# A short break for GpSimd behind each block's four scatters of the source sort

## The chip, the core and the metric

One core of a Trainium2 chip. The metric is the device time of one execution in microseconds, as the median over several runs. Engines are named as in the profile: PE is TensorE, DVE is VectorE, ACT is ScalarE, POOL is GpSimd, SP is the engine whose queue starts most of the loads. L638 is line 638 of the kernel.

## What is computed

Four graph layers on 100000 nodes of 128 features and 50000 edges (sources `src`, destinations `dst`, sorted by destination). Cut to what matters here:

```python
edge_index = stack([src, dst])
x = layernorm(x + L0(x, edge_index))     # two mean-aggregating convolutions
x = layernorm(x + L1(x, edge_index))     # four of them
x = layernorm(x + L2(x, src, dst, w))    # attention; here edges are grouped by src
x = layernorm(x + L3(x, edge_index, attr))   # attention grouped by dst
```

In L2 the sums run over the source: `num = segment_sum(ev * feat[dst], src)`. The edges come sorted by `dst`, so for this one layer the kernel needs the same edges sorted by `src`.

## The kernel before

**Stages.** First come tables and the sort; then eight rounds, each a walk over the edges (gather rows, sum by segment on DVE, scatter the sums) interleaved with dense work on units of 1024 nodes; last an out stage. The rounds begin when DVE raises `tables_done`, after the second table, which is built from the sorted list.

**The sort.** The edges stand in 98 blocks of 512 (4 columns of 128); two blocks are a pair, so there are 49 pairs. The source is sorted by two digits, one pass for each: digits of 512 values in pass 1, of 264 in pass 2. Each pass first counts (a loop over all blocks in which DVE writes one-hot matrices, L1370, and PE adds them up, L771), then places. Placing a block, for each of its four columns: PE brings the running ranks (L780, L786, L789), DVE picks each edge's place out of them (L1393) and writes the next column's one-hot matrix (L1379). After the four, DVE waits until the scatters that last used this slot have landed (`rec_out[q]`, two slots q = 0 and 1), copies the four columns of places into `place_idx[q]` (L1403) and the records into `rec_rows[q]` (L1404), and raises `slot_ready[q]`.

**POOL in the sort.** A loop over the 49 pairs (L633) with the two slots in its body (L634): it waits for `slot_ready[q]` (L635), and issues four indirect DMAs (L638), each of which scatters 128 records of 16 bytes to their places in DRAM (`rec_dram`). The DMA raises `rec_out[q]` when it lands. Nothing stands between the last scatter of one block and the wait for the next. At the end of a pass SP waits for all landings and loads the list again (L511 to L515).

**The same in the rounds.** There POOL issues four gathers (L658) or four scatters (L667) for a block, and behind each four a `pause` (L644 to L647): a memset of the small tile `rest`, which raises `paused`, and a wait of POOL itself for that semaphore. `PAUSES` counts them within a round, and `first_pause` is the number of those before a round.

ACT zeroes the two arrays of sums by DMA (`agg<-zeros`) in the first part of the sort.

Of the kernel before, what the change touches and what calls it, by code (L numbers as in the profile page):

```python
# [65 lines left out]
def gnn_kernel(nc, io, out):  # L66
# [12 lines left out]
    PAIRS = BLOCKS // 2  # L79
# [53 lines left out]
    with ExitStack() as ctx:  # L133
        def sb(name, shape, dt=F32):
            return ctx.enter_context(nc.sbuf_tensor(name, shape, dt))
# [4 lines left out]
        def sem(name):  # L140
            return ctx.enter_context(nc.semaphore(name))
# [126 lines left out]
        rest = sb("rest", [P, 8])  # L268
# [29 lines left out]
        paused = sem("paused")  # L298
# [110 lines left out]
        def order(r):  # L409
            return 1 if ROUNDS[r][0] == GAT else 0  # L410
# [59 lines left out]
        def _(sp):  # L470
# [14 lines left out]
            for r in range(NR):  # L485
                _, _, _, _, _, wl, wr, b = ROUNDS[r]
                if wl is not None:
                    load(w_l[r][:], wl)
                    load(w_r[r][:], wr)
                load(b_rep[:, r, :], b.to_broadcast([3, P]))  # L490
# [38 lines left out]
            attr_v = attr_dram.rearrange("(b k p) f -> b p k f", k=CPB, p=P)  # L529
            for r in range(NR):  # L530
                kind, tail, h_of, res_of, _, _, _, _ = ROUNDS[r]
                if r > 0:
                    for s in range(2):
# [79 lines left out]
        def _(pool):  # L613
# [15 lines left out]
            pool.affine_select(out=rest_ones[:], in_=rest_ones[:], compare_op=ALU.is_ge, fill=0.0, base=0,  # L629
                               pattern=[[-1, P]], channel_multiplier=1).then_inc(prep_pool, 1)  # L630

            for n in range(2):
                with pool.Fori(0, PAIRS) as i:  # L633
                    for q in range(2):  # L634
                        pool.wait_ge(slot_ready[q], n * PAIRS + i + 2)  # L635
                        pool.sem_inc(pool_turn, 1)
                        for k in range(CPB):
                            pool.indirect_dma_start(rec_dram[n], bass.IndirectOffsetOnAxis(place_idx[q][:, k:k + 1], 0),  # L638
                                                    rec_rows[q][:, k, :], None).then_inc(rec_out[q], 16)
            pool.wait_ge(tables_done, 1)  # L640
            pool.wait_ge(zeroed, ZERO_DMAS * 16)
            PAUSES = 4 * PAIRS - 2

            def pause(n):  # L644

                pool.memset(rest[:], 0.0).then_inc(paused, 1)
                pool.wait_ge(paused, n + 1)  # L647

            for r in range(NR):
                kind, _, h_of, _, _, _, _, _ = ROUNDS[r]  # L650
                first_pause = r * PAUSES
                if r > 0:
                    for s in range(2):
                        pool.wait_ge(stored[s], stored.at(r, 0))

                def gathers(q, r=r, kind=kind, h_of=h_of):
                    for k in range(CPB):
                        pool.indirect_dma_start(gath[q][:, k, :], None, h_of,  # L658
                                                bass.IndirectOffsetOnAxis(g_idx[q][:, k:k + 1], 0)).then_inc(gathered[q], 16)
                    if kind == TR:  # L660
                        for k in range(CPB):
                            pool.indirect_dma_start(gath_d[q][:, k, :], None, h_of,
                                                    bass.IndirectOffsetOnAxis(g_idx[q][:, CPB + k:CPB + k + 1], 0)).then_inc(gathered_d[q], 16)

                def scatters(q, r=r):
                    for k in range(CPB):
                        pool.indirect_dma_start(agg[order(r)], bass.IndirectOffsetOnAxis(s_idx[q][:, k:k + 1], 0), y_rows[q][:, k, :],  # L667
                                                None, bounds_check=N - 1, oob_is_err=False).then_inc(scattered[q], 16)

                def next_gathers(q, n, r=r):  # L670
                    pool.wait_ge(gt_ready[q], gt_ready.at(r, n - 1))
                    pool.wait_ge(gidx_ready[q], gidx_ready.at(r, n))
                    pool.sem_inc(pool_turn, 1)
                    gathers(q)

                def next_scatters(q, n, r=r):
                    pool.wait_ge(sidx_ready[q], sidx_ready.at(r, n))
                    pool.wait_ge(y_ready[q], y_ready.at(r, n))
                    pool.sem_inc(pool_turn, 1)
                    scatters(q)  # L680

                for q in range(2):

                    pool.wait_ge(gidx_ready[q], gidx_ready.at(r, 1))
                    gathers(q)
                if kind in STAGGERED:
                    for q in range(2):
                        next_gathers(q, 2)
                        pause(first_pause + q)
                    with pool.Fori(0, PAIRS - 2) as i:  # L690
                        for q in range(2):
                            next_scatters(q, i + 1)
                            pause(i * 4 + (first_pause + 2 + 2 * q))
                            next_gathers(q, i + 3)
                            pause(i * 4 + (first_pause + 3 + 2 * q))
                    for n in (PAIRS - 1, PAIRS):
                        for q in range(2):
                            next_scatters(q, n)
                            pause(first_pause + PAUSES - 4 + 2 * (n - PAIRS + 1) + q)
                    continue  # L700
                for q in range(2):
                    next_gathers(q, 2)
                    pause(first_pause + q)
                with pool.Fori(0, PAIRS - 2) as i:
                    for q in range(2):
                        next_scatters(q, i + 1)
                        pause(i * 4 + (first_pause + 2 + q))
                    for q in range(2):
                        next_gathers(q, i + 3)
                        pause(i * 4 + (first_pause + 4 + q))  # L710
                for n in (PAIRS - 1, PAIRS):
                    for q in range(2):
                        next_scatters(q, n)
                        pause(first_pause + PAUSES - 4 + 2 * (n - PAIRS + 1) + q)

# [263 lines left out]
        def _(act):  # L979
# [16 lines left out]

            for r in range(NR):
                kind, tail, _, _, h_to, _, _, _ = ROUNDS[r]
                h_to_roomy = roomy[{0: "node_a", 1: "node_x", 5: "node_b", 6: "node_x"}.get(r, "node_a")]
                act.wait_ge(keep_in, 16 * len([x for x in keep_loads if x <= r]))  # L1000
# [810 lines left out]
```

## Time and profile before

| | us |
|---|---|
| median of 3 runs | 13744.05 |
| lowest and highest | 13719.92 and 13744.11 |
| the profiled execution | 13742.03 |
| its span, first to last instruction | 13740.0 |

| engine | busy us | share of the span |
|---|---|---|
| PE | 8636.4 | 63% |
| DVE | 7413.6 | 54% |
| ACT | 4911.8 | 36% |
| POOL | 7611.2 | 55% |

The shares are means over stages with different limits. The sort lies between 205.5 us (first scatter) and 1331.6 us (last scatter) of the span. To read POOL's rows: a DMA_INDIRECT is busy while POOL makes the transfer's descriptors, the transfer itself follows; "idle before" in brackets is the time for which POOL stood still ahead of an instruction, and behind the arrow what ended it. "issue" is time in which the engine waited for nothing that the profile shows.

### The profile page before, as it was taken

To read this page: it belongs to the slowest core of one execution; us is meant where nothing else is said; L and a number is where in the kernel's file an instruction comes from. 1 tells how busy PE (TensorE), PEld (TensorE's weight loads), DVE (VectorE), ACT (ScalarE), POOL (GpSimd) and SP (SyncE) were. 2 spreads that over 40 slices of the span, in tenths; PEclk is the share of its full clock that TensorE was granted. 3 is DMA by queue.
4 is the path that set the end of the run, shared out by engine and by line. 5 is a ranking of instruction groups with operands and counts; after the bars stand their busy time and mean duration, and the time that the engine had idled before them with its cause. 6 is when DMAs were issued, how large, how long until landed. Compare 5 with 4: busy or idle time off the path is not lost. (4 is left out here: it accounts for less than half of the span.)

```text
span 13740.0 us, 225346 instructions
## 1 busy us (share of the span) xinstructions
PE 8636.4 (63%) x38502; PEld 5954.0 (43%) x38503; DVE 7413.6 (54%) x21148; ACT 4911.8 (36%) x11502; POOL 7611.2 (55%) x9015
## 2 busy tenths in 40 slices
PE   6764666666656656666566666444544468888855
PEld 2121455455544444454444555333333334444444
DVE  7765455577732222222222555688888855555566
ACT  0000222366632222222222444455555522222267
POOL 2756666566656666666666666433433356666500
PEclk9865667666666767666776776666666678888866
DMA  7000555566645545554554666433333333333367
GB/s 310 2 4 21 157 172 169 156 207 207 200 150 169 166 146 175 170 164 155 172 166 153 214 212 208 144 124 119 117 125 120 116 110 119 112 115 112 104 221 248
DMA packets 1169328, 2072.18 MB, mean 151 GB/s; under 512 B 283837, under 2 KB 292600, under 8 KB 1156370
## 3 DMA queue, kind: packets, MB, share of 16 engines
q1 hardware_dynamic: 662400, 1128.29, 26.6%
q10 hardware_dynamic: 268534, 564.37, 10.8%
q0 software_dynamic: 238336, 378.92, 9.9%
q14 instruction: 42, 0.34, 0.0%
q8 instruction: 16, 0.26, 0.0%
HBM read 1358.91 MB, written 773.68 MB: 155 GB/s over the span
## 5 line engine op out<-in xcount | busy, mean ns | idle before, releaser
L667 POOL DMA_INDIRECT agg<-y_rows,s_idx x3136 | 3187.5, 1016 | 2717.8 <-issue 1149.3
L923 PE MATMUL o_bank<-w_r,h_t 128*128 128x128 f32 x12544 | 2548.1, 366 | 0.0
L923 PEld LDWEIGHTS o_bank<-w_r,h_t 128*128 128x128 f32 x12544 | 2173.9, 261 | 528.2 <-issue 527.4
L1080 ACT ACTIVATE h_t<-ht_bank 128x512 f32<-128x512 f32 (+1 forms) x1568 | 886.8, 593 | 3279.0 <-PE ht_bank L914 3112.0
L1648 DVE TENSOR_TENSOR total<-o_bank,agg_in 128x512 f32<-128x512 f32 (+1 forms) x1568 | 1032.7, 686 | 1812.4 <-DMA agg_in<-agg 1236.2
L920 PE MATMUL o_bank<-b_parts,ones_parts 3*128 3x512 bf16 (+1 forms) x1568 | 778.8, 497 | 1274.9 <-ACT h_t L1080 1034.4
L658 POOL DMA_INDIRECT gath<-node_a,g_idx x1176 | 1134.7, 965 | 639.1 <-issue 292.3
L817 PE MATMUL edge_bank<-ident,gath 128*128 128x128 f32 x2352 | 554.2, 382 | 1406.3 <-DMA gath<-node_a,g_idx 555.4
L914 PE MATMUL ht_bank<-ident,h_in 128*128 128x128 f32 x6272 | 1196.0, 353 | 375.0 <-issue 274.8
L1447 DVE COPY g_idx<-idx 128x8 int32 (+1 forms) x784 | 156.1, 199 | 2197.7 <-DMA gath<-node_a,g_idx 945.2
L914 PEld LDWEIGHTS ht_bank<-ident,h_in 128*128 128x128 f32 x6272 | 1011.6, 187 | 588.8 <-issue 503.1
L658 POOL DMA_INDIRECT gath<-node_x,g_idx x784 | 782.7, 998 | 749.8 <-PE edge_bank L865 281.1
L638 POOL DMA_INDIRECT rec_dram<-rec_rows,place_idx x784 | 752.3, 960 | 576.5 <-DVE rec_rows L1404 360.3
L658 POOL DMA_INDIRECT gath<-node_b,g_idx x784 | 795.3, 1014 | 451.4 <-issue 186.8
L817 PEld LDWEIGHTS edge_bank<-ident,gath 128*128 128x128 f32 x2352 | 373.3, 192 | 1536.4 <-DMA gath<-node_a,g_idx 609.7
L1007 ACT ACTIVATE y_rows<-edge_bank,inv 128x128 f32<-128x128 f32 x2352 | 659.8, 372 | 1011.4 <-PE edge_bank L825 951.1
L825 PE MATMUL edge_bank<-w_l,run 128*128 128x128 f32 x4704 | 817.5, 339 | 278.7 <-DVE run L1464 277.4
L825 PEld LDWEIGHTS edge_bank<-w_l,run 128*128 128x128 f32 x4704 | 748.6, 247 | 337.2 <-issue 268.3
L920 PEld LDWEIGHTS o_bank<-b_parts,ones_parts 3*128 3x128 bf16 (+1 forms) x1568 | 148.7, 95 | 1628.2 <-ACT h_t L1080 1286.1
L1464 DVE TENSOR_TENSOR_SCAN run<-keep,run,edge_bank 128x512 f32<-128x512 f32 (+1 forms) x588 | 751.7, 1278 | 122.7 <-issue 66.3
L1147 ACT ACTIVATE h_out<-t,small 128x128 f32 (+1 forms) x1584 | 652.2, 482 | 324.7 <-DVE small L1637 173.7
L1174 ACT ACT_TABLE_LOAD x100 | 128.3, 1283 | 1376.3 <-DMA keep<-keep_dram 1329.3
(269 smaller groups left out, 14977.6 us busy)
## 6 DMA issues: line engine op xcount, KB each, us to landing
agg_in<-agg SPq DMA_DIRECT2D x1560, 256.0 KB
node_a<-h_out ACTq DMA_DIRECT2D x780, 256.0 KB
h_in<-node_a SPq DMA_DIRECT2D x780, 256.0 KB
node_x<-h_out ACTq DMA_DIRECT2D x392, 256.0 KB
node_b<-h_out ACTq DMA_DIRECT2D x392, 256.0 KB
h_in<-node_x SPq DMA_DIRECT2D x390, 256.0 KB
h_in<-node_b SPq DMA_DIRECT2D x390, 256.0 KB
agg<-zeros ACTq DMA_DIRECT2D x96, 1024.0 KB
```

What stands on the lines that cost most here:

```text
L638: pool.indirect_dma_start(rec_dram[n], bass.IndirectOffsetOnAxis(place_idx[q][:, k:k + 1], 0), rec_rows[q][:, k, :], None).then_inc(rec_ou ...
L658: pool.indirect_dma_start(gath[q][:, k, :], None, h_of, bass.IndirectOffsetOnAxis(g_idx[q][:, k:k + 1], 0)).then_inc(gathered[q], 16)
L667: pool.indirect_dma_start(agg[order(r)], bass.IndirectOffsetOnAxis(s_idx[q][:, k:k + 1], 0), y_rows[q][:, k, :], None, bounds_check=N - 1, ...
L817: last = pe.transpose(pe_bank[q][:, k * P:(k + 1) * P], gath[q][:, k, :], ident[:])
L825: last = pe.matmul(pe_bank[2 + q][:, k * P:(k + 1) * P], run[q][:, k * P:(k + 1) * P], w_l[r][:], start=True, stop=True, skip_group_check= ...
L914: last = pe.transpose(ht_bank[s][:, j * P:j * P + p], h_in[s][0:p, j, :], ident[0:p, 0:p])
L920: pe.matmul(o_bank[s][0:p, :], ones_parts[:, 0:p], b_parts[:, r, :].unsqueeze(1).to_broadcast([3, RPP, P]), start=True, stop=False, skip_g ...
L923: last = pe.matmul(o_bank[s][0:p, j * P:(j + 1) * P], h_t[s][:, j, 0:p], w_r[r][:], start=False, stop=j == RPP - 1, skip_group_check=True)
L1007: last = act.activation(y_rows[q][:, k, :], pe_bank[2 + q][:, k * P:(k + 1) * P], ACT.Copy, scale=inv[:, bass.ds(block_of(i, q, r), 1), k])
L1080: act.activation(h_t[s][:, :, 0:p], ht_bank[s][:].rearrange("p (j n) -> p j n", j=RPP)[:, :, 0:p], ACT.Copy).then_inc(ht_ready[s], 1)
L1464: dve.tensor_tensor_scan(run[q][:], keep_of(i, q), pe_bank[q][:], run[1 - q][:, BLOCK - 1:BLOCK], ALU.mult, ALU.add).then_inc(run_ready[q], 1)
L1648: dve.tensor_tensor(flat(total[s], p), o_bank[s][0:p, :], flat(agg_in[s], p), ALU.add).then_inc(sum_ready[s], 1)
```

## The change

The function `pause` is moved ahead of the sort, and the sort's loop calls it behind the four scatters of each block. The 196 raises of `paused` that this makes come before those of the rounds, so the rounds' numbers start from SORT_PAUSES.

```diff
+            PAUSES = 4 * PAIRS - 2
+            SORT_PAUSES = 4 * PAIRS
+
+            def pause(n):
+
+                pool.memset(rest[:], 0.0).then_inc(paused, 1)
+                pool.wait_ge(paused, n + 1)
+
             for n in range(2):
                 with pool.Fori(0, PAIRS) as i:
                     for q in range(2):
...
                         for k in range(CPB):
                             pool.indirect_dma_start(rec_dram[n], bass.IndirectOffsetOnAxis(place_idx[q][:, k:k + 1], 0),
                                                     rec_rows[q][:, k, :], None).then_inc(rec_out[q], 16)
+                        pause(i * 2 + (n * 2 * PAIRS + q))
             pool.wait_ge(tables_done, 1)
             pool.wait_ge(zeroed, ZERO_DMAS * 16)
-            PAUSES = 4 * PAIRS - 2
-
-            def pause(n):
-
-                pool.memset(rest[:], 0.0).then_inc(paused, 1)
-                pool.wait_ge(paused, n + 1)
-
             for r in range(NR):
                 kind, _, h_of, _, _, _, _, _ = ROUNDS[r]
-                first_pause = r * PAUSES
+                first_pause = SORT_PAUSES + r * PAUSES
```

## Rows read from the trace of the kernel before

**Rows 1.** Busy tenths in 40 slices of the span, ScalarE.

```profile
ACT  0000222366632222222222444455555522222267
```

**Rows 2.** Stages of the sort: busy us and count by engine, PEclk, DMA share, GB/s.

```profile
205.00:318.00 113.00, 70.58 (x232) 18.63 (x231) 79.99 (x272) 0.00 (x0) 73.90 (x77) 0.91 0.93 364
318.00:705.00 387.00, 288.85 (x918) 76.93 (x918) 310.49 (x1069) 0.00 (x0) 290.81 (x303) 0.87 0.03 2
...
833.00:1333.00 500.00, 280.63 (x1161) 106.05 (x1161) 289.96 (x1355) 0.00 (x0) 375.95 (x392) 0.56 0.03 2
1333.00:1378.00 45.00, 2.70 (x15) 2.42 (x16) 7.18 (x19) 1.12 (x1) 0.10 (x1) 0.50 0.47 178
```

**Rows 3.** Waits of 318 to 705 us: total us, times, longest us.

```profile
POOL rec_dram L638 <- issue: 87.0, 272, 1.7
DVE place_idx L1403 <- DMA rec_dram<-rec_rows,place_idx: 34.8, 51, 1.8
...
POOL rec_dram L638 <- DVE rec_rows L1404: 9.4, 31, 0.3
```

**Rows 4.** Waits of pass 2, 833 to 1333 us.

```profile
DVE place_idx L1403 <- DMA rec_dram<-rec_rows,place_idx: 146.5, 96, 2.4
POOL rec_dram L638 <- DVE rec_rows L1404: 128.5, 52, 113.0
```

**Rows 5.** Waits of 205 to 318 us.

```profile
POOL rec_dram L638 <- DVE rec_rows L1404: 221.7, 18, 201.7
...
DVE place_idx L1403 <- DMA rec_dram<-rec_rows,place_idx: 21.5, 17, 3.0
```

**Rows 6.** By line: ns min/median/max; the scatters, and L1379 in 318 to 705 us.

```profile
L638 POOL DMA_INDIRECT rec_dram<-rec_rows,place_idx x784: 952/958/1131, 205.5 to 1331.6; - x196
L1379 DVE TENSOR_SCALAR keep<-keep x306: 341/349/592, 317.9 to 704.2; 128x512 bf16<-128x512 f16 x153
```

**Rows 7.** Timeline of POOL in the sort and behind it: start us, us, instruction.

```profile
217.38 0.96 POOL L638 DMA_INDIRECT rec_dram<-rec_rows,place_idx  x1 [1.90 <-DVE rec_rows L1404]
...
229.20 0.96 POOL L638 DMA_INDIRECT rec_dram<-rec_rows,place_idx  x1 [1.88 <-DVE rec_rows L1404]
...
1002.65 0.96 POOL L638 DMA_INDIRECT rec_dram<-rec_rows,place_idx  x1 [0.30 <-DVE rec_rows L1404]
1003.91 0.96 POOL L638 DMA_INDIRECT rec_dram<-rec_rows,place_idx  x1 [0.31 <-issue]
...
1007.70 0.96 POOL L638 DMA_INDIRECT rec_dram<-rec_rows,place_idx  x1 [0.30 <-issue]
...
1377.90 0.97 POOL L658 DMA_INDIRECT gath<-in_x_dram,g_idx  x1 [45.32 <-DVE g_idx L1440]
```

**Rows 8.** The memsets of the rounds' pauses by line: ns min/median/max.

```profile
L646 POOL MEMSET rest<- x1552: 118/141/170, 1394.5 to 13096.2; 128x8 f32 x194
```

**Rows 9.** Timeline of POOL around pauses of three rounds.

```profile
8003.12 0.12 POOL L646 MEMSET rest<- 128x8 f32 x1
8004.08 0.95 POOL L658 DMA_INDIRECT gath<-node_a,g_idx  x1 [0.84 <-POOL rest L646]
...
8008.77 0.13 POOL L646 MEMSET rest<- 128x8 f32 x1
8010.15 1.03 POOL L667 DMA_INDIRECT agg<-y_rows,s_idx  x1 [1.25 <-issue]
...
8015.04 0.14 POOL L646 MEMSET rest<- 128x8 f32 x1
8016.08 0.98 POOL L667 DMA_INDIRECT agg<-y_rows,s_idx  x1 [0.90 <-POOL rest L646]
...
3010.09 1.03 POOL L667 DMA_INDIRECT agg<-y_rows,s_idx  x1 [1.37 <-issue]
...
9535.34 0.12 POOL L646 MEMSET rest<- 128x8 f32 x1
9536.41 1.03 POOL L667 DMA_INDIRECT agg<-y_rows,s_idx  x1 [0.95 <-POOL rest L646]
```

## The prediction

> **What bounds the kernel now.** The change touches only the stretch in which the edges are sorted by source, so I read the views in this order: the slices of the whole span, the busy times by stage, the waits inside each stage, the timeline of GpSimd (POOL) in it, and last the same timeline in the rounds, where the break that is to be added already exists.
>
> In the slices ScalarE is idle for the first four fortieths [rows 1]: the rounds have not begun. The last scatter of the sort starts at 1331.6 us [rows 6], and the first gather of the rounds at 1377.90 us, after an idle of 45.32 us that ends on a copy of VectorE [rows 7]. That copy follows the tables of the sorted list, so nothing of the rounds runs beside the sort. What the sort takes longer is paid in full. The profile's own chain does not show this, as it only follows the last out stage back.
>
> By stage [rows 2]: the sort from 318 to 705 us keeps POOL busy 290.81 of 387 us, and the second pass 375.95 of 500 us. These are 303 and 392 scatters. One scatter takes 0.958 us (952 to 1131 ns, 784 of them) [rows 6], and 0.30 us lie between one and the next whether a new block begins or not [rows 7]. That makes 1.263 us a scatter and 5.05 us a block of four: in the timeline 1002.65 to 1007.70.
>
> Is that 0.30 us a wait for somebody? In the waits of 318 to 705 us POOL waits for VectorE's list of rows (L1404) 31 times for 9.4 us in all, 0.30 us each, no more than the gap that has no releaser (272 times, 87.0 us, 0.32 us) [rows 3]. The other direction has real waits: VectorE stands 34.8 us (51 times) and in the second pass 146.5 us (96 times) until a scatter has landed and its list can be overwritten [rows 3, 4]. So POOL's own issue sets the pace from 318 us to the end of pass 1 and through pass 2, apart from the 113.0 us before pass 2, in which the counting loop runs [rows 4].
>
> From 205 to 318 us it is otherwise. There the zeroing fills the DMA engines (share 0.93, against 0.03 later) [rows 2], VectorE waits up to 3.0 us for landings, and POOL waits for VectorE: 221.7 us in 18 waits, of which 201.7 is the start [rows 5]. A pair of blocks there takes 11.82 us, 217.38 to 229.20 [rows 7], against 10.10 later.
>
> **The change part by part.**
>
> It adds 196 breaks, one behind each block's four scatters: a memset of 128x8 and a wait of POOL for that memset. Queued behind the wait is the next block's wait for its slot and its four scatters; who waits for those is VectorE, for a free slot, and at a pass's end SP, which loads the sorted list. The memset alone takes 0.141 us (118 to 170 ns over 1552) [rows 8], but the price is the whole gap from the last scatter's end to the next one's start, against 0.30 us now. The rounds show it where nothing else was late; a memset starts as the DMA instruction ahead of it ends:
>
> - from gather to gather inside a loop body 8003.12 to 8004.08, 0.96 us; from scatter to scatter 8015.04 to 8016.08, 1.04 us [rows 9]. The sort's scatters have no bounds check, as the gathers have none, so I take 0.97 us: 0.67 us added.
> - over the loop's back edge 8008.77 to 8010.15, 1.38 us, and in another stretch 1.48 us (the idle of 1.37 us and the memset) [rows 9]. The same gather-to-scatter step without a back edge is 9535.34 to 9536.41, 1.07 us. The back edge therefore costs 0.31 to 0.41 us more, which in the sort is now hidden under the running scatters and behind a wait is not. 0.97 + 0.33 = 1.30 us: 1.00 us added.
>
> How many count: pass 1 has 98 blocks, of which 19 (77 scatters) lie before 318 us [rows 2]; the other 79 boundaries and the 97 of pass 2 are POOL's own, 176. Half are inside the body, half are back edges: 88 x 0.67 + 88 x 1.00 = 147 us. The last break of each pass stands behind the last scatter and delays none.
>
> The 19 early boundaries: with breaks a pair asks POOL for 8 x 0.958 + 6 x 0.30 + 0.97 + 1.30 = 11.73 us, and it takes 11.82 now. The landings hide nearly all; without that cover it would be 19 x 0.83 = 16 us. I take 2 us.
>
> Moving the function and the offset SORT_PAUSES in the rounds' thresholds change constants only; the rounds' waits and their instructions stay the same: nothing.
>
> What is late next: the block grows from 5.05 to 5.88 us on average. VectorE is busy 310.49 of 387 us in pass 1, 4.1 us a block, and 289.96 of 500 in pass 2 [rows 2]; both fit. The landings then come long before the slot is wanted.
>
> A rule that speaks against this reading: the Trainium skill, "SBUF — State Buffer", Who interferes with whom, says that GpSimd and a VectorE instruction in a 2-port mode block each other entirely, by order of issue. By it the stretches of scatters could be holding VectorE or be held by it, a break would give time back, and the sum would be that of the second rival below. This trace speaks against it for POOL: its scatters take 952 ns at the least and 958 in the median [rows 6].
>
> Sum: 13742.0 us is the profiled execution (span 13740.0 and 2 us around it); 13742 + 147 + 2 = 13891 us. The median of the runs shown is 13744, so the same sum from there is 2 us more, which is nothing beside their spread of 24.
>
> Bounds of the sum: with 0.96 and 1.27 us for the two gaps, 88 x 0.66 + 88 x 0.97 = 143; a few breaks may fall together with the rare gaps of up to 1.7 us that POOL shows anyway [rows 3], and take 5 us less: 138, or 13880. With 1.04 and 1.48: 88 x 0.74 + 88 x 1.18 = 169, and 16 for the early blocks: 185, or 13927.
>
> **The rivals.**
>
> - The break is hidden: what releases POOL is not its own issue but the list from VectorE, and the break only fills a wait. For it: VectorE's copies are named as releaser in 31 gaps of pass 1. Against it: those gaps are no longer than the others, and VectorE waits for POOL's landings, not the reverse. Time 13744 us. It decides only if POOL's idle in front of a block exceeds 0.97 us, which it does before 318 us alone.
> - Faster: VectorE paces the sort, and POOL's unbroken stream holds VectorE back on the shared path. For it: the one-hot instruction L1379 takes 0.349 us in the median and up to 0.592 in pass 1 [rows 6], so something delays single ones by 0.24 us. If a break freed one such in each block and VectorE were the bound, 196 x 0.24 = 47 us would come back: 13695 us. It decides from the point where VectorE has no idle left in a block; it now waits for landings 34.8 us in pass 1 and 146.5 in pass 2 [rows 3, 4], so this is unlikely.
> - TensorE takes over in pass 1: with fewer matmuls a microsecond its granted clock, 0.87 there and 0.56 in the less busy pass 2 [rows 2], could fall to 0.5 (1.2 GHz). Its busy time of 288.85 us would stretch to at most 288.85 x 0.87 / 0.5 = 503 us, while 76 blocks at 5.88 us give it 447: 56 us more, 13947 us. Against: busy time over-counts overlapping matmuls, and a TensorE bound needs nearly all of pass 1 at the lower level.
> - The break is dearer than in the rounds: each also meets a gap of the 1.7 us kind, 1.4 us more. 176 x 1.4 = 246: 14137 us. Against: the rounds show no such regular gap behind their breaks.
>
> **How the numbers follow.** Forecast 0.83 (13880 to 13927), hidden 0.05, faster by VectorE 0.03, TensorE's clock 0.06, dearer 0.03. The range reaches from 13868 (the forecast's low end less half of the spread of the runs) to 13948, which takes in the clock's case; outside are 0.11 of the rivals and what I mis-size. A measurement of this kernel can tell about 0.2% (27 us) from no change: slower by more than that are the forecast, the clock and the dearer break, 0.92; within it the hidden break, 0.05; faster 0.03.
>
> **What the profile of the changed kernel would show.** Between the sort's blocks a memset, then a gap of 0.97 us inside the body and 1.30 us at the back edge, with 0.30 us left inside a block; a pair of blocks in 11.7 to 11.8 us instead of 10.1. The last scatter at some 1480 us instead of 1331.6, and the rounds shifted by that much and not otherwise changed. VectorE's waits for landings longer by what POOL loses, some 0.8 us a block, since it fills its slots one block ahead. What would prove me wrong: a gap at the break near 0.3 us, scatters shorter than 0.95 us, or a pair of blocks that still takes 10.1 us (hidden, or faster); TensorE at 1.2 GHz throughout pass 1 with VectorE waiting for it (the third rival).

## The result and the profile after

| | median us | against before |
|---|---|---|
| before, beside it | 13744.08 (4 runs, 13719.92 to 13749.15) | |
| changed | 13871.1 (4 runs, 13868.71 to 13882.94) | 1.0101, 95% interval 1.0088 to 1.0114 |

By the medians the change costs 127 us in this comparison and 139 in a second one (below), about 1.0%; the ratio 1.0101 stands for 139 us as well, and its interval for 121 to 157. The profiled execution of the changed kernel has a span of 13881.2 us, 141.2 more than the profiled one before.

In the changed kernel L637 is the memset of the break, L646 the scatter, L1405 and L1406 VectorE's two copies. The timeline of GpSimd in pass 2, two breaks and the block between them (start us, us, instruction; in brackets the idle before it), which answers to [rows 7]:

```profile
1002.10 0.96 POOL L646 DMA_INDIRECT rec_dram<-rec_rows,place_idx  x1 [0.30 <-issue]
1003.05 0.13 POOL L637 MEMSET rest<- 128x8 f32 x1
1004.27 0.96 POOL L646 DMA_INDIRECT rec_dram<-rec_rows,place_idx  x1 [1.10 <-issue]
1005.54 0.96 POOL L646 DMA_INDIRECT rec_dram<-rec_rows,place_idx  x1 [0.31 <-issue]
1006.80 0.96 POOL L646 DMA_INDIRECT rec_dram<-rec_rows,place_idx  x1 [0.30 <-issue]
1008.07 0.96 POOL L646 DMA_INDIRECT rec_dram<-rec_rows,place_idx  x1 [0.30 <-issue]
1009.02 0.12 POOL L637 MEMSET rest<- 128x8 f32 x1
1009.96 0.96 POOL L646 DMA_INDIRECT rec_dram<-rec_rows,place_idx  x1 [0.82 <-POOL rest L637]
...
1015.98 0.96 POOL L646 DMA_INDIRECT rec_dram<-rec_rows,place_idx  x1 [1.10 <-issue]
```

The gap over the back edge runs from the memset's start at 1003.05 to 1004.27, 1.22 us, and the one in the loop's body from 1009.02 to 1009.96, 0.94 us. Inside a block nothing changed. From 1004.27 to 1015.98 a pair takes 11.71 us instead of 10.10.

The sort's scatters by line, before and after; first the groups of the page (busy us, mean ns, then idle in front of them), then duration (ns min/median/max) and the first and last start of the changed kernel, which answers to [rows 6]:

```profile
L638 POOL DMA_INDIRECT rec_dram<-rec_rows,place_idx x784 | 752.3, 960 | 576.5 <-DVE rec_rows L1404 360.3 <-issue 216.2
```

```profile
L646 POOL DMA_INDIRECT rec_dram<-rec_rows,place_idx x784 | 754.2, 962 | 692.5 <-DVE rec_rows L1406 330.8
...
L646 POOL DMA_INDIRECT rec_dram<-rec_rows,place_idx x784: 954/958/1131, 205.8 to 1473.7; - x196
```

A scatter takes 958 ns in the median as before; over all 784 they take 2 us more. The idle in front of them grows by 116 us; with 196 memsets of 0.12 us, 24 us, that is 140 us. The last scatter starts at 1473.7 us instead of 1331.6, 142.1 later: the whole difference of the spans. The waits of the sort, 200 to 1500 us (total us, times, longest):

```profile
DVE place_idx L1405 <- DMA rec_dram<-rec_rows,place_idx: 333.5, 190, 4.2
POOL rec_dram L646 <- DVE rec_rows L1406: 330.8, 17, 202.0
POOL rec_dram L646 <- issue: 287.3, 676, 2.2
...
POOL rec_dram L646 <- POOL rest L637: 74.4, 91, 0.8
```

VectorE waits longer for landings (it was 204.9 us over the same stretch before), so it has only more room. VectorE's list ends a wait of GpSimd 17 times, among them the start (202.0) and the counting ahead of pass 2. It was 103 times before, but most of those were gaps of the usual 0.30 us [rows 3].

The step from the sort to the rounds is as before [rows 7], 142 us later, and what follows is as long as before (13881.2 - 1520.0 = 12361 us against 13740.0 - 1377.9 = 12362):

```profile
1473.70 0.95 POOL L646 DMA_INDIRECT rec_dram<-rec_rows,place_idx  x1 [0.30 <-issue]
1474.65 0.13 POOL L637 MEMSET rest<- 128x8 f32 x1
1520.04 0.97 POOL L660 DMA_INDIRECT gath<-in_x_dram,g_idx  x1 [45.27 <-DVE g_idx L1442]
```

### The profile page after: what moved, and what is told of

It is laid out like the page before. It is cut to its first block and busy times, and to the rows that moved or that the text cites. A ratio compares the mean times of both kernels' runs of the same rounds, so it can differ in the third digit from the quotient of the medians.

```text
span 13881.2 us, 225738 instructions
## 1 busy us (share of the span) xinstructions
PE 8626.3 (62%) x38502; PEld 5938.8 (43%) x38503; DVE 7412.0 (53%) x21148; ACT 4912.2 (35%) x11502; POOL 7639.6 (55%) x9211
## 5 line engine op out<-in xcount | busy, mean ns | idle before, releaser
L646 POOL DMA_INDIRECT rec_dram<-rec_rows,place_idx x784 | 754.2, 962 | 692.5 <-DVE rec_rows L1406 330.8
```

## The experiments

The theory: GpSimd's own issue paces the sort, and a break costs the gap that it opens, because GpSimd can prepare nothing while it waits for its memset. The rivals: the break falls into a wait; VectorE is the real pace; the memset itself, and not the halt, is what costs. Each experiment is compared with runs of the kernel before on the same chip.

| kernel | us over before | ratio, 95% interval | last scatter of the sort, us |
|---|---|---|---|
| the changed kernel again | 138.9 | 1.0103 (1.0088 to 1.0119) | 1474.6 |
| break in the loop's body alone | 59.2 | 1.0046 (1.0032 to 1.006) | 1391.8 |
| break at the back edge alone | 82.1 | 1.0072 (1.0058 to 1.0085) | 1413.9 |
| seven pairs written out, no break | 18.6 | 1.0009 (1.0001 to 1.0018) | 1332.0 |
| seven pairs written out, break | 130.0 | 1.0094 (1.008 to 1.0107) | 1459.2 |
| memset, waited for later | 11.2 | 1.0011 (1.0002 to 1.002) | 1332.8 |
| one VectorE memset more a block | 1.2 | 0.9999 (0.999 to 1.0007) | 1334.7 |
| no breaks in the rounds | -741.7 | 0.9463 (0.945 to 0.9476) | 1333.1 |
| the same, breaks in the sort | -605.2 | 0.956 (0.9544 to 0.9576) | 1473.7 |
| rounds: memsets waited for later | -730.7 | 0.9468 (0.9453 to 0.9484) | 1332.4 |

### The changed kernel again

> The changed kernel once more, as the base of the runs beside it. Theory (POOL's own issue sets the sort's pace, and each break costs the gap that it opens: 0.94 us inside the loop's body and 1.22 us at its back edge against 0.30 us, as the profile after shows): last scatter of the sort about 1474 us, time 13744 + 142 = 13886. The first comparison gave 127 us more, so 13870 to 13886 would both fit; over 13900 or under 13850 would not.

138.9 us, the last scatter at 1474.6 us: as expected. In the first comparison the kernel before had a median of 13744 us, in this one 13730; that is why the 127 us came out low.

### The break at one of its two places

```diff
-                        pause(i * 2 + (n * 2 * PAIRS + q))
+                        if q == 0:
+                            pause(i + n * PAIRS)
```

> The break stands only behind the first block of each pair, inside the loop's body (98 breaks). Theory: 88 of them are paid, each 0.94 - 0.30 = 0.63 us: 56 us more than before, so about 13800, and the gap at the back edge stays at 0.30 us. Rival, the price is one of a refilled sequencer and not of the gap (each break costs about the same wherever it stands): half of the 142 us, 71 us, 13815. Rival, what costs is the total of POOL's work and part is hidden by VectorE's list: under 40 us.

The other kernel has `q == 1`:

> The break stands only behind the second block of each pair, so that the loop's back edge follows it (98 breaks). Theory: 88 are paid, each 1.22 - 0.30 = 0.91 us: 80 us more than before, about 13824, and the gap inside the body stays at 0.30 us. Rival of an equal price: 71 us, 13815. Together with the break inside the body alone the two must give the whole change if POOL's issue is the only thing that the breaks lengthen.

59.2 us (theory 56, equal prices 71) and 82.1 us (theory 80, equal prices 71); together 141.3 us against 138.9 for both in one kernel. The times alone do not decide: the interval of the first reaches from 44 to 82 us and takes in the 71, that of the second from 80 to 117. The last scatter does: it starts 60.2 and 82.3 us later than before, 142.5 together, against 143.0 in the changed kernel run beside them. So the prices differ with the place, and they add up. The timelines, first the break in the body alone, then the one at the back edge alone:

```profile
1006.93 0.12 POOL L637 MEMSET rest<- 128x8 f32 x1
1007.87 0.96 POOL L646 DMA_INDIRECT rec_dram<-rec_rows,place_idx  x1 [0.82 <-POOL rest L637]
...
1012.96 0.96 POOL L646 DMA_INDIRECT rec_dram<-rec_rows,place_idx  x1 [0.31 <-issue]
```

```profile
1003.30 0.12 POOL L637 MEMSET rest<- 128x8 f32 x1
1004.52 0.96 POOL L646 DMA_INDIRECT rec_dram<-rec_rows,place_idx  x1 [1.09 <-issue]
...
1009.57 0.95 POOL L646 DMA_INDIRECT rec_dram<-rec_rows,place_idx  x1 [0.30 <-issue]
```

0.94 and 1.22 us again; the unbroken boundary of each keeps its 0.30 us (1012.96 and 1009.57 are first scatters of a block).

### Is it the back edge that makes one gap longer?

```diff
-                with pool.Fori(0, PAIRS) as i:
-                    for q in range(2):
-                        pool.wait_ge(slot_ready[q], n * PAIRS + i + 2)
+                with pool.Fori(0, PAIRS // 7) as j:
+                    for m, q in [(m, q) for m in range(7) for q in range(2)]:
+                        pool.wait_ge(slot_ready[q], j * 7 + (n * PAIRS + m + 2))
```

> The kernel before with seven pairs written out in the sort's loop body, so that 14 back edges are left of 98; no break. Theory: without a break the back edge's instructions run under the scatters, so nothing changes: the time before within 10 us, the gap 0.30 us everywhere. Rival, part of the 0.30 us is the loop: faster by up to 84 x 0.1 = 8 us or more.

> The changed kernel with seven pairs written out in the loop body. Theory: behind a break the back edge's instructions are exposed, 1.22 - 0.94 = 0.28 us; about 6 of 7 back edges are gone, 88 x 6/7 x 0.28 = 21 us less than the changed kernel's 139: about 118 us over the time before, 13848. Rival, the longer gap belongs to the second slot and not to the back edge: as the changed kernel, 13869.

With breaks the gap behind the second slot falls from 1.22 to 0.99 us where the back edge is gone; the one behind the first slot stays at 0.94 (each from a memset's start to the next scatter's start):

```profile
1000.76 0.13 POOL L637 MEMSET rest<- 128x8 f32 x1
1001.71 0.96 POOL L646 DMA_INDIRECT rec_dram<-rec_rows,place_idx  x1 [0.82 <-POOL rest L637]
...
1006.49 0.12 POOL L637 MEMSET rest<- 128x8 f32 x1
1007.48 0.96 POOL L646 DMA_INDIRECT rec_dram<-rec_rows,place_idx  x1 [0.87 <-POOL rest L637]
```

The sort ends 15.4 us earlier than in the changed kernel run beside the first experiments (1459.2 against 1474.6), where 21 were expected: 0.05 us of most of these gaps stayed. The 11 back edges that are left behind 318 us still have the long gap, 1.30 to 1.35 us. So the longer gap belongs to the back edge, mostly; what the 0.05 us are is open. The time of the whole, 130.0 us over before, does not decide between the expected 118 and the rival's 139: its interval is 110 to 147. Without breaks the writing out changes nothing in the sort (last scatter at 1332.0, and 0.30 us ahead of a block with or without a back edge), as the back edge lies under running scatters; but the whole came out 18.6 us slower by the medians (the ratio's interval is 1 to 25 us), against an expectation of 10 at most. No row accounts for it: behind the last scatter the profiled execution takes 12398 us, 10 less than that of the kernel before. Why is open.

### The halt, or the memset?

```diff
                         for k in range(CPB):
                             pool.indirect_dma_start(rec_dram[n], bass.IndirectOffsetOnAxis(place_idx[q][:, k:k + 1], 0),
                                                     rec_rows[q][:, k, :], None).then_inc(rec_out[q], 16)
-                        pause(i * 2 + (n * 2 * PAIRS + q))
+                            if k == 1:
+                                pool.wait_ge(paused, i * 2 + (n * 2 * PAIRS + q + 1))
+                                pool.sem_inc(pool_turn, 1)
+                        pool.memset(rest[:], 0.0).then_inc(paused, 1)
```

> The memset stays behind each block's four scatters, but POOL waits for it only after the second scatter of the next block, when it has long been done (one more raise of an idle counter goes with that wait). Theory: what costs is that POOL's next instructions cannot be prepared while it waits for the memset; a memset alone takes 0.12 to 0.15 us and lies partly in the 0.30 us gap, so 0 to 25 us over the time before, 13730 to 13755, with gaps of 0.30 to 0.45 us. Rival, it is the memset between two indirect DMAs that costs, whether waited for or not: 139 us, 13869.

This tells the most. All 196 memsets are there, and all waits for them; only each wait stands two scatters later in the stream:

```profile
1001.06 0.95 POOL L647 DMA_INDIRECT rec_dram<-rec_rows,place_idx  x1 [0.30 <-issue]
1002.01 0.13 POOL L652 MEMSET rest<- 128x8 f32 x1
1002.32 0.96 POOL L647 DMA_INDIRECT rec_dram<-rec_rows,place_idx  x1 [0.19 <-POOL rest L652]
1003.59 0.96 POOL L647 DMA_INDIRECT rec_dram<-rec_rows,place_idx  x1 [0.30 <-DVE rec_rows L1411]
```

From the end of a block's last scatter (1002.01) to the next one's start are 0.31 us, as without any memset: the memset's 0.13 us lie inside the gap that is there anyway. The sort ends at 1332.8 us. The whole is 11.2 us over before (1.0002 to 1.002); the sort has 1 us of that, and the rest is open, as in the kernel with seven pairs written out. So the memset between two scatters costs nothing, and neither does a wait as such. What costs is to wait at once. Two scatters queued ahead of the wait are enough to cover it.

The trace of the kernel before has the same price where GpSimd stands still for VectorE's list, between 205 and 318 us:

```profile
239.92 0.18 DVE L1404 COPY rec_rows<-keep 128x16 f32 x1
...
240.88 0.96 POOL L638 DMA_INDIRECT rec_dram<-rec_rows,place_idx  x1 [1.72 <-DVE rec_rows L1404]
```

The list is ready at 240.10 us, and the scatter starts 0.78 us later; ahead of pass 2 it is 0.79 us (832.49 to 833.28), and behind a memset 0.82 us. So it is the halt that costs, whoever is waited for. That GpSimd prepares its next scatters only when the halt is over is the reading that fits; how much of the 0.8 us is preparing and how much the way of the signal is not shown.

### Does VectorE pace the sort?

```diff
+                        dve.memset(total[q][:, 0:2, :], 0.0)
                         dve.wait_ge(rec_out[q], (i + n_pass * PAIRS) * CPB * 16)
```

> The kernel before with one more memset of VectorE (128x256) in each block of the sort, ahead of its wait for the landings. Theory: POOL sets the pace and VectorE waits for landings 0.46 us a block in pass 1 and 1.5 us in pass 2, so an instruction of some 0.2 us disappears there: the time before within 10 us. Rival, VectorE paces the sort: 196 x 0.2 = 40 us or more, 13770.

The added memset takes 0.272 us, 76 times between 318 and 705 us; the second and third line are VectorE's waits for landings there and in pass 2:

```profile
L1402 DVE MEMSET total<- 128x256 f32 x76 | 20.7, 272 | 0.1
...
DVE place_idx L1404 <- DMA rec_dram<-rec_rows,place_idx: 27.1, 52, 1.5
...
DVE place_idx L1404 <- DMA rec_dram<-rec_rows,place_idx: 122.2, 96, 2.3
```

196 x 0.272 = 53 us more work changed the time by 1.2 us (0.999 to 1.0007). In pass 2 nearly all of it (24 of 26 us) came out of the waits for landings, 146.5 to 122.2 us; between 318 and 705 us it was 7.7 of 20.7, from 34.8 to 27.1 [rows 3, 4], and VectorE still has waits left. VectorE does not pace the sort behind 318 us, and a break that freed it there could bring nothing.

### The same break in the rounds

```diff
             def pause(n):
-
-                pool.memset(rest[:], 0.0).then_inc(paused, 1)
-                pool.wait_ge(paused, n + 1)
+                pass
```

> The kernel before without any break in the rounds either (1552 memsets and waits fewer), the sort as before. If a break is only a price, as in the sort, and POOL sets the pace of the rounds too, some 1100 breaks behind which POOL waits for nothing else give back 0.65 to 1.1 us each: 700 to 1000 us faster, about 12900. If the rounds are paced by other engines, the breaks lie in their waits: within 30 us of 13744. If a break gives something in the rounds that it does not give in the sort, this is slower than before.

12988.41 us: 741.7 us faster than before, 5.4%. On average each of the 1552 breaks cost 0.48 us, so a good part of them lay on the path. GpSimd's first gather behind a block of scatters, which waited 1.0 us for the memset before (first view), follows after 0.30 us without breaks (second view):

```profile
3022.10 0.99 POOL L658 DMA_INDIRECT gath<-node_a,g_idx  x1 [1.01 <-POOL rest L646]
```

```profile
3007.58 0.98 POOL L665 DMA_INDIRECT agg<-y_rows,s_idx  x1 [0.30 <-issue]
3008.87 0.98 POOL L656 DMA_INDIRECT gath<-node_a,g_idx  x1 [0.30 <-issue]
```

and VectorE's waits for gathers to land, so that it can overwrite their indices (total us and times; before, then without breaks), fall by 668 us:

```profile
  DVE g_idx L1447: 2169.7, 548
```

```profile
  DVE g_idx L1445: 1502.0, 485
```

With the change's breaks put on top of that kernel:

> The break in the sort alone: the kernel without breaks in the rounds, with the change's 196 breaks in the sort. Theory: the sort runs by itself, so its price does not depend on the rounds: 139 us more than the kernel without any break (12988), 13127. Rival, the price in the sort is partly one that the rounds' breaks share (a common counter or a later start): less than 100 us more.

13131.19 us, 142.8 more than 12988.41; as the two ran beside different runs of the kernel before, the fairer difference is 741.7 - 605.2 = 136.5 us. The last scatter starts 140.6 us later (1473.7 against 1333.1). The price in the sort is its own.

And with the memsets kept in the rounds, but each waited for after the second DMA of the next block:

```diff
             def pause(n):
 
                 pool.memset(rest[:], 0.0).then_inc(paused, 1)
-                pool.wait_ge(paused, n + 1)
+
+            def earlier_memset(n):
+
+                pool.wait_ge(paused, n + 1)
+                pool.sem_inc(pool_turn, 1)
...
                 def scatters(q, m, r=r):
...
+                        if k == 1:
+                            earlier_memset(m)
```

> The kernel before with all 1552 memsets of the rounds, but POOL waits for each only after the second DMA of the next block (with one raise of an idle counter). Theory: as in the sort, the halt costs and not the memset, so nearly all of the 742 us come back: 12990 to 13060. Rival, in the rounds it is the memset between the DMAs that slows their stream: 13730.

13005.63 us, 730.7 us faster than before. In the rounds, too, a halt costs and a memset does not:

```profile
3007.10 0.12 POOL L648 MEMSET rest<- 128x8 f32 x1
3007.41 0.95 POOL L664 DMA_INDIRECT gath<-node_a,g_idx  x1 [0.18 <-POOL rest L648]
```

The kernel without any breaks is the fastest of all that were run.

## Why the prediction was right

- **The bound** was read rightly. GpSimd's issue at 0.958 + 0.30 us a scatter paces the sort behind 318 us: VectorE's added work vanished, the breaks' gaps were paid one for one, and the span grew by what the last scatter was late. One reading went by rows that do not hold it: 1002.65 and 1007.70 [rows 7] are second scatters of their blocks, so the gap ahead of a new block does not stand there. Over the whole trace behind 318 us it is 0.30 or 0.31 us, save for the 113 us ahead of pass 2, so the reading was right.
- **The price of a break**, taken from the breaks in the rounds, was close and a little high. In the body 0.94 instead of 0.97 us, the value of a gather behind a gather [rows 9]; at the back edge 1.22 instead of 1.30, as the back edge adds 0.28 and not the 0.31 to 0.41 read there. With the measured gaps the 176 boundaries give 88 x 0.63 + 88 x 0.91 = 136 us; summed over the boundaries of the trace it is 60.9 in pass 1 behind the zeroing and 74.8 in pass 2, 136 as well. Predicted were 147.
- **The early blocks** cost 1.3 us more over the 19 of them; 2 were taken, 16 was the bound.
- **What the sum lacked**: six rare gaps, 1.69 us before, grew to 2.21 us, 3 us in all; for the low bound I had let them swallow breaks instead. The rounds of the kernel before had shown it: there GpSimd stops at every 104th DMA in most cases, mostly for about 2.05 us, as in the line below. The prediction's "no such regular gap" in the rounds overlooked this; that it does not come with each break was right. So the trace's 142 us are 136 + 1 + 3, and 2 us of longer scatters.

```profile
7999.65 0.97 POOL L658 DMA_INDIRECT gath<-node_a,g_idx  x1 [2.05 <-issue]
```

- **The whole**: 13891 was forecast, 13871 measured. Of the 20 us the sum's terms are 7 (149 against 142). Nearly all of the remaining 13 lie between the profiled execution, which took 13882.9, and the median of its runs. The median is 9 us under the forecast's own band (13880 to 13927) and 3 us above the low end of the range, which half of the runs' spread had pushed down to 13868: that the time fell inside is partly luck. The mechanism does not rest on it, as the last scatter came 142 us later.
- **The sides** held as well: VectorE's waits for landings grew, by 128.6 us over the sort or 0.66 us a block where some 0.8 were said. TensorE's granted clock did not fall in pass 1 behind 318 us, 0.88 against 0.87 [rows 2], so the third rival never began:

```profile
318.00:780.00 462.00, 293.62 (x933) 78.38 (x931) 313.81 (x1086) 0.00 (x0) 309.90 (x391) 0.88 0.02 2
```

- **The dearer break** did not come: apart from the rare gaps, the breaks behind 318 us lie within three hundredths of 0.94 and 1.22 us, but for four of 1.34 to 1.38 us.

## What to carry to other kernels

An engine that paces a stage by its own issue pays for every halt in its stream, and the price is not the instruction waited for but the whole gap to the next one, which an existing break elsewhere in the same trace shows. Where a wait on one's own earlier instruction is needed, put it two queued DMAs later: the same memset and the same wait then cost 1 us in the sort, and 11 of 742 us in the rounds. And a break that is found to be a pure cost in one loop is worth trying to take out of the others: here that was 5.4%. What the breaks in the rounds were put there for, no run here shows.

## What the runs showed of the hardware

- GpSimd's stream runs ahead of the DMA instruction that is busy, and a halt in it costs 0.8 us from the end of what is waited for to the next scatter, a memset (0.82) or VectorE's list (0.78). With the wait two scatters behind the memset the gap is 0.31 us, with the wait right behind it 0.94. A loop's back edge is free while scatters run and costs about 0.28 us behind a halt.
- At every 112th scatter of the sort GpSimd stands for 1.6 to 1.7 instead of 0.30 us, always between the first and the second scatter of a pair's first block. Where a break at the back edge came just before it, the stop took 2.21 us; with the break in the body alone it stayed at 1.68. The changed kernel, then the one before:

```profile
370.97 0.97 POOL L646 DMA_INDIRECT rec_dram<-rec_rows,place_idx  x1 [1.10 <-issue]
374.15 0.97 POOL L646 DMA_INDIRECT rec_dram<-rec_rows,place_idx  x1 [2.21 <-issue]
```

```profile
362.28 0.96 POOL L638 DMA_INDIRECT rec_dram<-rec_rows,place_idx  x1 [0.30 <-issue]
364.93 1.05 POOL L638 DMA_INDIRECT rec_dram<-rec_rows,place_idx  x1 [1.69 <-issue]
```

What GpSimd does in that stop is not shown by any run here.
